# An adjacency matrix read twice: a third turned buffer, held columns, and one TensorE order over both readings

### What does this kernel compute?

```python
def _L0_gnn_ref(x, adj, W):
    A_hat = adj + jnp.eye(adj.shape[0], dtype=adj.dtype)
    d_inv_sqrt = jnp.sum(A_hat, axis=1) ** (-0.5)
    A_norm = d_inv_sqrt[:, None] * A_hat * d_inv_sqrt[None, :]
    support = x @ W.T
    out = A_norm @ support
    return jax.nn.relu(out)
...
def _L0_ffn_ref(x, ...):
    fx = (x @ W_fx.T + b_fx).reshape(B, N, H, P).transpose(0, 2, 1, 3)
    xm = (x @ W_x.T + b_x).reshape(B, N, H, P).transpose(0, 2, 1, 3)
    temp = jnp.maximum(temperature, 1e-06)
    sw = jax.nn.softmax((xm @ W_slice.T + b_slice) / temp, axis=-1)
    snorm = sw.sum(2)
    st = jnp.einsum('bhnc,bhng->bhgc', fx, sw) / (snorm + 1e-05)[..., None]
    ot = _hydra(st, ...)                       # 64 slices: small
    out = jnp.einsum('bhgc,bhng->bhnc', ot, sw)
    return out @ out_w.T + out_b
...
x = x + _L0_gnn_ref(_layernorm(x, axis=-1), adj, L0_gnn_W)
x = x + _L0_ffn_ref(_layernorm(x, axis=-1)[None], ...)[0]
```

### What was edited?

The `turned` buffers become three and the slots of the ring five, in both readings. For the row blocks 0 and 2 the columns of the block right of the diagonal (K+1) are turned in the first reading into `kept`, a part of the store of `sup` and `rows` that isn't in use yet, and contracted once their scale is known; the second reading leaves those four units out. TensorE takes one list of units over both readings: the diagonals of row 6 come after the first unit of row 7, and the diagonals of row 7 after the first unit of the second reading. The order in which row blocks are finished is 7, 5, 6, 4, ... . The preparation of the next row's `sup` moves from a row's start to its ninth piece. Relu and its scale move from VectorE to ScalarE; the logits are negated through the temperature, so that one minimum takes the place of a maximum and a negation; and a tile's normalized rows are computed once, into a ring of 8, instead of twice.

```diff
--- before.py
+++ after.py
@@ -21,8 +21,10 @@
 Q = 32
 UP = PR // Q
 NW = WC // Q
-SLOTS = 7
-SLOTS2 = 5
+SLOTS = 5
+TURNED = 3
+HELD = (0, 2)
+AHEAD_OF_LAST = 2
 ACT_U = 5
 H = 8
 HD = 64
...
@@ -70,45 +79,97 @@
     def __init__(self):
         self.n, self.held, self.count = 0, {}, {"N": {}, "C": {}}
 
-    def piece(self, slots, at, kind, K, h, r, J, m):
-        slot = at % slots
+    def piece(self, kind, K, h, r, J, unit):
+        slot = self.n % SLOTS
         count = self.count[kind]
         count[slot] = count.get(slot, 0) + (64 if kind == "C" else 16)
-        p = Piece(self.n, slot, self.held.get(slot), count[slot], kind, K, h, r, J, m)
+        p = Piece(self.n, slot, self.held.get(slot), count[slot], kind, K, h, r, J, unit)
         self.held[slot] = self.n
         self.n += 1
         return p
 
-
-def plan_first_reading(blocks, ring):
-
-    plan, m = [], 0
+    def unit(self, u):
+        pieces = [self.piece("C", u.K, u.h, r, u.J, u) for r in range(2)]
+        u.ready = pieces[-1].n + 1
+        return u, pieces
+
+
+def plan_readings(blocks, ring):
+
+
+
+    first, second, order = [], [], []
+    buf_user, seq = {}, 0
+    held = {}
     for K in range(blocks):
-        sums = [("N", h, r, J) for J in range(K + 1, blocks) for h in range(2) for r in range(2)]
+        skip = K + 1 if K in HELD else K
+        last = K + 1 if K in HELD else K
+        sums = [("N", h, r, J) for J in range(skip + 1, blocks) for h in range(2) for r in range(2)]
         below = [("C", h, J) for J in range(K) for h in range(2)]
-        row = []
-        for item in sums[:2] + spread(below, sums[2:]) + [("C", h, K) for h in range(2)]:
+        keep = [("H", h, K + 1) for h in range(2)] if K in HELD else []
+        row, diagonal = [], []
+        for item in sums[:2] + spread(below + keep, sums[2:]) + [("C", h, K) for h in range(2)]:
             if item[0] == "N":
                 _, h, r, J = item
-                row.append((None, [ring.piece(SLOTS, ring.n, "N", K, h, r, J, None)]))
+                row.append((None, [ring.piece("N", K, h, r, J, None)]))
+                continue
+            kind, h, J = item
+            u = Unit(K, h, J, J == 0, J == last, (2 * K + h) % 4)
+            row.append(ring.unit(u))
+            if kind == "H":
+                u.buf = ("held", h)
+                held.setdefault(K, []).append(u)
             else:
-                _, h, J = item
-                u = Unit(m, K, h, J, J == 0, J == K, (2 * K + h) % 4)
-                row.append((u, [ring.piece(SLOTS, ring.n, "C", K, h, r, J, m) for r in range(2)]))
-                m += 1
-        plan.append(row)
-    return plan, m
-
-
-def plan_second_reading(blocks, ring, m):
-    plan, at = [], 0
+                u.buf = ("turned", seq % TURNED)
+                seq += 1
+                if J == K:
+                    diagonal.append(u)
+                else:
+                    order.append(u)
+            u.buf_before = buf_user.get(u.buf)
+            buf_user[u.buf] = u
+        first.append(row)
+        if K == blocks - 2:
+
+            carried = diagonal
+            order.append(("degrees", K))
+            continue
+        if K == blocks - 1:
+            at = next(i for i, o in enumerate(order) if o in row_units(row))
+            order[at + 1:at + 1] = held.get(K - 2, []) + carried
+        order.append(("degrees", K))
+        if K < blocks - 1:
+            order += held.get(K - 1, []) + diagonal
+    third = {b for b in range(TURNED)} - {u.buf[1] for u in diagonal}
     for f in range(2, 2 * blocks):
-        I, h = blocks - 1 - f // 2, f % 2
-        for J in range(I + 1, blocks):
-            u = Unit(m, I, h, J, J == I + 1, J == blocks - 1, (f + 2) % 4)
-            plan.append((f, u, [ring.piece(SLOTS2, at + r, "C", I, h, r, J, m) for r in range(2)]))
-            m, at = m + 1, at + 2
-    return plan, m
+        I, h = block_of(f, blocks), f % 2
+        start = I + 2 if I in HELD else I + 1
+        for J in range(start, blocks):
+            u = Unit(I, h, J, J == start, J == blocks - 1, (f + 2) % 4)
+            second.append((f, *ring.unit(u)))
+            i = len(second) - 1
+            u.buf = ("turned", min(third) if i == 0 else (i + seq) % 2)
+            u.buf_before = buf_user.get(u.buf)
+            buf_user[u.buf] = u
+            if i == 1:
+                order += diagonal
+            order.append(u)
+    m = 0
+    for o in order:
+        if isinstance(o, Unit):
+            o.m = m
+            m += 1
+    return first, second, order, m, diagonal[-1].m + 1
+
+
+def row_units(row):
+    return [u for u, _ in row if u]
+
+
+def block_of(f, blocks):
+
+    order = [blocks - 1, blocks - 3, blocks - 2] + list(range(blocks - 4, -1, -1))
+    return order[f // 2]
 
 
...
-        turned = sb("turned", [P, 2, NW, HB])
-        sup = sb("sup", [P, TILES, D])
-        rows = sb("rows", [P, FB, HB])
+        turned = sb("turned", [P, TURNED, NW, HB])
+
+
+        store = sb("store", [P, 2 * TILES * D])
+        sup = store[:, 0:TILES * D].rearrange("p (t d) -> p t d", d=D)
+        rows = store[:, TILES * D:2 * TILES * D].rearrange("p (b n) -> p b n", n=HB)
+        kept = store[:, 5 * NW * D:5 * NW * D + 2 * NW * HB].rearrange("p (h w n) -> p h w n", h=2, w=NW)
         x1 = rows[:, :, :].rearrange("p b (t d) -> p (b t) d", d=D)
 
 
-        spare = raw[:, SLOTS2:SLOTS, :].rearrange("p a b -> p (a b)")
+
+        spare = turned[:, 2, :, :].rearrange("p a b -> p (a b)")
         logit = spare[:, 0:1024].rearrange("p (a b) -> p a b", a=2)
         expd = spare[:, 1024:2048].rearrange("p (a b) -> p a b", a=2)
         sw = spare[:, 2048:3072].rearrange("p (a b) -> p a b", a=2)
         sw_sum = spare[:, 3072:3584]
-        xns = spare[:, 3584:4096].rearrange("p (a b) -> p a b", a=4)
-        xn_a, xn_b = xns[:, 0:2, :], xns[:, 2:4, :]
+        XN = 8
+        xn = sup[:, 0:XN, :]
...
         TINY_FIRST = 3
         TINY = 16 * (len(tiny) - TINY_FIRST)
 
-        def lead(K):
-
-            return 2 if K < NB - 1 else 0
+        PREPARE = 8
+        SAVE = 6
+
+        def saves(K):
+
+            return [] if K == 0 or K - 1 in HELD else [K - 2, K - 1] if K - 2 in HELD else [K - 1]
+
+
+        slices_free = max([m_first] + [u.m + 1 for _, u, _ in second_plan if u.buf == ("turned", 2)])
+        all_units = [o for o in pe_order if isinstance(o, Unit)]
+        first_units = {u for row in first_plan for u in row_units(row)}
+
+        def columns(u):
+            return kept[:, u.buf[1]] if u.buf[0] == "held" else turned[:, u.buf[1]]
 
         block = ctx.enter_context(nc.Block())
...
@@ -511,16 +595,17 @@
             def contract(u):
                 b = u.bank
                 if u.first:
-                    f = 2 * (NB - 1 - u.K) + u.h
-                    if u.m < m1:
+                    f = half_of[u.K, u.h]
+                    if u in first_units:
                         if 2 * u.K + u.h >= 4:
                             pe.wait_ge(row_done, 2 * u.K + u.h - 3)
                     elif f < 4:
                         pe.wait_ge(row_done, 2 * NB - 2)
                     else:
                         pe.wait_ge(fin_sums, f - 3)
+                pe.wait_ge(piece_v, u.ready)
                 for w in range(NW):
-                    ins = pe.matmul(acc[b][:, :], sup[:, u.J * NW + w, :], turned[:, u.m % 2, w, :],
+                    ins = pe.matmul(acc[b][:, :], sup[:, u.J * NW + w, :], columns(u)[:, w, :],
                                     start=(u.first and w == 0), stop=(u.last and w == NW - 1), skip_group_check=True)
                 ins.then_inc(mm_done, 1)
 
...
+            def degrees(K):
+                wait_step(pe, deg_v, "row1", K)
+                if K >= 1:
+                    wait_step(pe, deg_a, "sqrt", K - 1)
+                cols = bank_d[:, 0:NW].rearrange("p (m r) -> p m r", r=2)
+                for r in range(2):
+                    pe.matmul(cols[:, :, r], by_col[:, r, :], mid[:, :], start=(r == 0), stop=False, skip_group_check=True)
+                for t in range(2):
+                    pe.matmul(bank_d[:, 4 * t:4 * t + 4], by_nat[:, t, :], group[:, :], start=False, stop=False,
+                              skip_group_check=True)
+                for h in range(2):
+                    pe.matmul(bank_d[:, NW + T4 * h:NW + T4 * (h + 1)], by_row[:, h, :], high[:, :], start=False,
+                              stop=False, skip_group_check=True)
+                pe.matmul(bank_d[:, NW:2 * NW], ident[:, :], nsum[:, :], start=False, stop=True, skip_group_check=True)\
+                    .then_inc(deg_t.sem, 1)
+
+            order = iter(pe_order)
+            for o in order:
+                if not isinstance(o, Unit):
+                    degrees(o[1])
+                    if o[1] == NB - 1:
+                        break
+                    continue
+                if o.J >= o.K:
+                    wait_step(pe, deg_v, "scaled", o.J)
+                contract(o)
```

(166 more changed lines are left out.)

84 lines of the change are left out of this document (30 added, 54 removed).

### Where does the old version spend its time?

The page is one execution under the profiler, slowest core; times in us unless marked ns, Lnnn a source line. Parts: engine busy times, 40 slices in busy tenths (PEclk is TensorE's granted clock), DMA queues, the critical chain, the costliest instruction groups (busy, mean ns, idle before and its releaser), DMA issues.

```text
span 1662.1 us, 14047 instructions
## 1 busy us (share of the span) xinstructions
PE 1220.9 (73%) x3170; PEld 589.9 (35%) x3170; DVE 1237.6 (74%) x1845; ACT 662.7 (40%) x2833; POOL 947.3 (57%) x1266
## 2 busy tenths in 40 slices
PE   1015264387387696797997889798989989896698
PEld 1012031233243342343443444344444444442454
DVE  5475676766687787798799579798697969786644
ACT  3444345445364554554654012322323233335111
POOL 1211424244365475488585359899988998975001
PEclk9998677688698798799999889998999999998589
DMA  9999989999999899899998478778876887776555
GB/s 315 403 340 378 348 293 358 299 316 326 285 310 316 247 321 301 238 299 291 266 292 242 127 225 245 238 239 258 245 232 214 265 254 232 245 220 152 104 128 150
DMA packets 240435, 438.68 MB, mean 264 GB/s; under 512 B 88264, under 2 KB 138568, under 8 KB 240352
## 3 DMA queue, kind: packets, MB, share of 16 engines
q0 software_dynamic: 153472, 288.45, 58.8%
q1 hardware_dynamic: 86880, 149.35, 27.6%
HBM read 415.69 MB, written 20.97 MB: 263 GB/s over the span
## 4 chain that ended last, share of the span: by engine, by line
PE 45%; DVE 22%; DMA 20%; POOL 6%; issue 5%; ACT 1%; SPq 0%; DVEq 0%; ACTq 0%; POOLq 0%
PE acc L523 34%; DMA raw<-in_adj 20%; DVE turned L839 7%; POOL raw L1275 5%; PE acc L718 3%; PE bank_ab L610 2%; DVE part_c L859 2%; DVE part_n L845 2%; DVE sup L878 1%; DVE raw L855 1%; DVE bn L866 1%; DVE mx L1049 1%; DVE raw L1045 1%; PE bank_c L602 1%; DVE bn L1025 1%
## 5 line engine op out<-in xcount | busy, mean ns | idle before, releaser
L1275 POOL DMA_DIRECT2D raw<-in_adj x1024 | 726.8, 717 | 505.2 <-DVE turned L839 260.9
L523 PE MATMUL acc<-turned,sup 128*128 128x512 f32 x2048 | 942.9, 619 | 89.7 <-DVE turned L839 52.2
L839 DVE STREAM_TRANSPOSE turned<-raw 128x2048 f32<-128x2048 f32 x256 | 584.3, 2297 | 145.9 <-PE acc L523 141.3
L523 PEld LDWEIGHTS acc<-turned,sup 128*128 128x128 f32 x2048 | 406.0, 200 | 603.9 <-issue 504.0
L741 ACT ACTIVATE bank_ab<-raw 128x256 f32<-128x256 f32 x576 | 213.8, 371 | 279.6 <-DMA raw<-in_adj 174.1
L795 ACT ACTIVATE raw<-raw,neg_mx 128x64 f32<-128x64 f32 x512 | 170.5, 335 | 194.6 <-POOL raw L1321 136.4
L859 DVE TENSOR_REDUCE part_c<-raw 128x3 f32<-128x768 f32 x144 | 134.5, 934 | 64.2 <-DMA raw<-in_adj 63.0
L845 DVE TENSOR_REDUCE part_n<-raw 128x1 f32<-128x1024 f32 x112 | 131.2, 1204 | 51.6 <-DMA raw<-in_adj 51.6
L559 PE MATMUL bank_d<-mid,row_st 128*128 128x4 f32 x32 | 8.1, 358 | 188.9 <-DVE nat L908 188.9
L735 ACT ACTIVATE bank_ab<-raw 128x1024 f32<-128x1024 f32 x112 | 114.8, 1025 | 72.1 <-DMA raw<-in_adj 67.2
L788 ACT ACTIVATE xnT<-bank_ab 128x128 fp32r<-128x128 f32 x64 | 17.7, 276 | 229.6 <-PE bank_c L604 180.2
(11 more groups left out here) (220 smaller groups left out, 952.1 us busy)
## 6 DMA issues: line engine op xcount, KB each, us to landing
raw<-in_adj POOLq DMA_DIRECT2D x1024, 256.0 KB, 6.4
raw<-in_adj SPq DMA_DIRECT2D x112, 1024.0 KB, 12.8
raw<-sw_dram SPq DMA_DIRECT2D x64, 256.0 KB, 7.1
sw_dram<-raw POOLq DMA_DIRECT2D x56, 256.0 KB, 4.8
sup<-in_x SPq DMA_DIRECT2D x32, 128.0 KB, 15.1
x_in<-in_x SPq DMA_DIRECT2D x16, 256.0 KB, 4.6
out_x<-raw POOLq DMA_DIRECT2D x16, 256.0 KB, 4.1
x_in<-in_L_ffn_hy_in_w SPq DMA_DIRECT2D x9, 256.0 KB, 14.6
```

Source lines behind the costliest of these rows:

```text
L523: ins = pe.matmul(acc[b][:, :], sup[:, u.J * NW + w, :], turned[:, u.m % 2, w, :], start=(u.first and w == 0), stop=(u.last and w == NW - ...
L839: dve.transpose(turned[:, p.m % 2, :, p.r * PR:(p.r + 1) * PR].rearrange("p w (u q) -> p u w q", q=Q), raw[:, p.slot, :].rearrange("p (u w ...
L1275: pool.dma_start(raw[Q * a:Q * (a + 1), p.slot, :], src).then_inc(g_in[p.slot], 16)
```

### How fast was the old version?

| | before |
|---|---|
| median of 3 runs | 1659.59 us |
| the profiled execution, its own time | 1664.05 us |
| its span in the trace | 1662.1 us |
| TensorE busy | 1220.9 us (73%) |
| VectorE busy | 1237.6 us (74%) |
| ScalarE busy | 662.7 us (40%) |
| GpSimd busy | 947.3 us (57%) |
| moved by the transfers | 438.68 MB, mean 264 GB/s |
| transposes L839 | 256, mean 2297 ns |
| contraction matmuls L523 | 2048, mean 619 ns (16 are one unit) |

### What happened to the run time?

The edit cost 1.8% of the run time.

The kernel after takes 1690.34 us (median of 4 runs, 1684.58 to 1694.44) against 1659.80 us (4 runs, 1659.39 to 1660.28): the ratio is 1.0181, with a 95% interval of 1.0165 to 1.0198. It is 30.5 us slower; forecast was 1612 us, 48 us faster. The profiled executions of both kernels are some 4 us above their medians.

What follows compares the result with a forecast made beforehand. The first reading, to some 900 us, was taken as bound by transfers, the second by TensorE, closely followed by GpSimd. Sum: 1659.6 - 28 - 24 + 4 = 1612 us, range 1582 to 1640 us.

Steps and rivals of the forecast that it cites:

- The first reading is bound by its transfers: First reading, up to some 900 us: transfers bound it, their share still 0.96 from 800 to 900 us.
- Two slots fewer, charged within the 4 us for all that was added: First reading: five slots keep less in flight, eight pieces are turned through GpSimd's issues; together charged 4 us, an estimate.
- transfers that starve whenever VectorE pauses: First 900 us, five slots: share falls by 0.06, costing 54 us, 1666 us; slower by over 0.2% had chance 0.07.
- Four units left out of the second reading, 28 us forecast: Second reading: 32 load issues and 4 contractions removed, 23 us by GpSimd, 28 us by TensorE; 28 taken.
- The price of a contraction: Second reading, TensorE: each contraction left out was priced at 85.41/12 us, four of them 28 us.
- The held contractions move to where TensorE has room: First reading: takes the 4 contractions removed from the second, since TensorE has room there; no cost named for the move.
- The third buffer and the reordered diagonals, 24 us forecast: Row ends in first reading: VectorE goes on; 8 us back at each of two dips, 8 us at 890 us.

### Why was the prediction wrong?

The kernel became 30.5 us slower, where it was forecast to be 48 us faster, because the first reading, which is bound by its transfers, starves. Two causes of like size make it so, each shown by taking it away: with 7 slots instead of 5 the kernel after takes 1654.5 us instead of 1690.3 (35.8 us), and with no block held also 1654.5 us (35.8 us); with both it takes 1622.2 us. (The kernels with 7 slots have the tail's weights laid over another matrix to make room; their output is not that of the reference, their instructions and waits are.) Everything else in the change is a gain of 37.6 us (1659.8 to 1622.2).

- **The first reading is bound by its transfers: right.** Their share over the first 500 us is 0.99, 0.94 to 0.95 and 0.90 with neither, either and both of the two causes.
- **Two slots fewer, charged within the 4 us for all that was added: this step failed.** In the full kernel the slots cost 35.8 us, and 63 us in the kernel before with its ring cut to 5. The prediction named this way to end slower, transfers that starve whenever VectorE pauses, and priced it at 54 us, but held it unlikely; the loss from holding, which comes on top, it did not name. The trace of before could have told it: from 26.3 to 37.0 us VectorE set up the logits and took no piece, while whole-row pieces (1.05 MB at 410 GB/s) land every 2.56 us, so four arrive. With 7 slots the share stayed at 1.03 from 30 to 50 us; the kernel before with 5 slots shows 0.85 there, and 0.17 from 36 to 38 us. It ran dry although 5 slots times 2.56 us are 12.8 us, more than the pause: a slot is taken too while its piece is on its way or is being read. Two slots bridge 5.1 us more of a pause with whole-row pieces, and 7.2 us with the others at their 292 GB/s (estimates from those two rates). VectorE takes no piece for 6.9 to 7.0 us at each row's start in the kernel before, and for 5.0 us or more around each row's ninth piece in the kernel after, where the next row is prepared. How the 35.8 us divide among such pauses was not isolated.
- **Four units left out of the second reading, 28 us forecast: this step failed too.** The second reading got no shorter by it (617 us with none held, 621 us after; at 7 slots 618 and 619 us). The 60 softmax steps of the tiles are laid over its units; with four units fewer, 11 units instead of 7 carry two steps. A unit with one step takes 8.53 us, one with two 18.18 us, of which TensorE waits 6.23 us for VectorE. So 4 x 8.53 = 34 us were saved and 4 x 9.65 = 39 us paid. With none held and the steps begun four units later, so that 11 units carry two and four more carry none, the reading took 651 us: beside the 621 us of the kernel after, with as many doubled units, the four units are worth 30 us. The price of a contraction, 7.1 us, was right; that the steps would be doubled in place of them was missed.
- **The held contractions move to where TensorE has room: wrong, and this is most of what holding costs.** TensorE had room on average (53 and 60 us busy of 100 from 200 to 300 and from 300 to 400 us in the kernel before), but the held units can be contracted only once the next row is scaled, and they stand before its diagonals: two held units and two diagonals in one go, 31 us at the start of row 4 (473.5 to 504.4 us) and 29 us at that of row 2. For that time SyncE waits to load a weight or an x, and ScalarE for a weight or to save the sums, and so pieces neither leave their slots nor are issued; the share falls to 0.13 from 490 to 500 us. With seven eighths of the held contractions left out, and all else as it was, the kernel took 1669.6 us, 20.7 us less than 1690.3. The other 15 us of holding's 35.8 are not isolated. Row 0 alone, in which nothing is contracted yet, is 7 us longer with blocks held (its degree matmuls start at 126.5 us against 119.8); 1.05 MB take 2.56 us at the 410 GB/s of whole-row pieces and 3.59 us at 292 GB/s, so by an estimate four held pieces make 4 of those 7 us.
- **That one could free SyncE by issuing the small loads elsewhere** was an idea formed after the result, and it fell in the form tried: with them on ScalarE the kernel took 1724.2 us, because ScalarE too waits for TensorE there, and it also releases the slots.
- **The third buffer and the reordered diagonals, 24 us forecast: right in direction and about in size.** At 7 slots and with none held, row 7's degree matmuls, with which the first reading ends, start at 885 us instead of 913, so 28 us, and the shares at the starts of rows 5 and 6 are 1.05 and 1.05 where they were 0.62 and 0.59. At 5 slots the rest of the change gains more, 1722.8 to 1654.5 us. The buffer, the order and the later preparation of the next row were not tried apart. The remaining gain of some 10 us falls behind the first reading (from row 7's degree matmuls to the tail's first long run of matmuls 618 us instead of 632). There VectorE has less to do, and the diagonals of row 7 move into it; which of these gives how much was not tried apart either.

The windows of the kernel with 7 slots and none held, at the starts of rows 5 and 6 (window; us, then busy us of PE, PEld, DVE, ACT and POOL (x instructions), PEclk, DMA share, GB/s):

```profile
560.00:580.00 20.00, 20.00 (x48) 8.85 (x47) 18.95 (x37) 14.10 (x59) 10.96 (x17) 1.00 1.05 307
...
670.00:690.00 20.00, 20.00 (x48) 8.87 (x47) 18.95 (x36) 10.43 (x45) 12.93 (x19) 1.00 1.05 292
```

### What carries over to other kernels?

Where transfers bind a stage, slots of the ring are time: before trading them for another buffer, measure the longest pause of the engine that frees them. The slots times the landing time of a piece must exceed it by some pieces, for those on their way and the one being read: here 12.8 us of slots ran dry in a pause of 10.7 us, and 17.9 us (7 slots of 2.56 us) did not. Room on an engine counts only where the moved work may stand: work that must be done in one go ahead of everything else blocks each queue that waits for that engine, however idle it is on average. And leaving units out of a loop that carries other steps saves nothing if the steps are then doubled up: count the steps' time too.

### What did the runs show that was not expected?

The kernel before loses nearly twice as much by 5 slots (63 us) as the new order does (32 to 36 us): that the third `turned` buffer stands in for part of the ring there fits this, but it was not tried apart. And whole-row pieces filled 409 GB/s at a share of 1.03, while the pieces that are turned, fetched through GpSimd, had 292 GB/s at a share of 1.05 where they were alone. The windows of the kernel before, from 60 to 70 us and from 820 to 880 us (window; us, then busy us of PE, PEld, DVE, ACT and POOL (x instructions), PEclk, DMA share, GB/s):

```profile
60.00:70.00 10.00, 0.00 (x0) 0.00 (x0) 4.88 (x4) 4.60 (x8) 0.00 (x0) 1.00 1.03 409
820.00:880.00 60.00, 60.00 (x141) 26.59 (x140) 53.99 (x36) 33.69 (x161) 49.17 (x71) 1.00 1.05 292
```

So a piece that changes its kind costs transfer time even though its bytes stay the same: 3.59 us instead of 2.56 for 1.05 MB, by these two rates.
